# Masked keys from PSUM, stacks in runs of parts, and a dimension-major order of queries and keys

## The diff under test

The columns of the query and key weights of one 128-row unit are reordered from head-major to dimension-major by copies of ScalarE (`w_q0`, `w_q2`, `w_k2`), with a wait for the weights in front. The parts in DRAM then have a layout in which a run of parts 0, 1, 2 of one head group is one rectangular piece: a stack is loaded in three pieces of 48, 32 and 16 partitions where it was loaded in six of 16, and the order of the parts in the stacks is changed to fit. In layer 2 the key unit comes first; ScalarE and VectorE each make one half of the masked copies straight from PSUM; all splits of layer 2 are on GpSimd; the second query and key units are computed between the row maxima. `head` is made on VectorE from the identity.

```diff
-Q_PARTS = (0, 0, 0, 1, 1, 2)
-K_PARTS = (0, 1, 2, 0, 1, 0)
+Q_PARTS = (0, 1, 2, 0, 1, 0)
+K_PARTS = (2, 1, 0, 1, 0, 0)
+RUNS = ((0, 3), (3, 2), (5, 1))
...
+        w_q0 = Kg[:].bitcast(F32).rearrange("p (c n) -> p c n", c=DC)
+        w_q2, w_k2 = (t.rearrange("p (c n) -> p c n", c=DC) for t in (Kg[:].bitcast(F32), OT[:, 0:DC * D]))
...
-        d_gq = dram("d_gq", (3, D, T), BF16)
+        d_gq = dram("d_gq", (2, 3 * P, T), BF16)
...
-                def parts(t, d, order):
-                    for r, part in enumerate(order):
-                        load(t[:].bitcast(BF16)[r * HD:(r + 1) * HD, o:o + GH * T].rearrange("p (h t) -> p h t", h=GH),
-                             d[part, rows, :].rearrange("(h d) t -> d h t", d=HD), s)
+                def parts(t, d, first):
+                    for row, count in RUNS:
+                        rows = d[g // 2, first(count) * P:(first(count) + count) * P, :].rearrange("(p h) t -> p h t", h=2 * GH)
+                        load(t[:].bitcast(BF16)[row * HD:(row + count) * HD, o:o + GH * T].rearrange("p (h t) -> p h t", h=GH),
+                             rows[:, heads, :], s)
...
-            for u in range(4):
-                n = 3 + u
-                if u == 0:
-                    sp.wait_ge(split_done, n)
-                else:
-                    sp.wait_ge(late_split_done, u)
+            for u, n in enumerate((4, 3, 5, 6)):
+                sp.wait_ge(late_split_done, u + 1)
...
-            for u in (1, 2, 3):
+            for u, n in enumerate((4, 3, 5, 6)):
                 pool.wait_ge(a_drained, A["xnT2"] + u + 1)
-                for k in (1, 2, 3):
-                    split_step(3 + u, k, late_split_done)
+                for k in range(0 if n == 4 else 1, 4):
+                    split_step(n, k, late_split_done)
...
             std(1)
+            act.wait_ge(w0b_in, 16 * N_W0B)
+            for c in range(DC):
+                by_head = w_qkv0[:, c, 0:D].rearrange("p (u h d) -> p u d h", u=2, d=HD)
+                op = act.activation(w_q0[:, c, :].rearrange("p (u d h) -> p u d h", u=2, d=HD), by_head, ACT.Copy)
+            op.then_inc(by_dimension, 1)
             copy_units([xnT[:, c, :] for c in range(DC)])
...
-            for u in range(4):
-                v, b = split_place(3 + u)
+            for unit in (4, 3, 5, 6):
+                v = split_place(unit)[0]
                 src = take()
-                act.activation(b[:, 0], src, ACT.Copy).then_inc(part0_cut, 1)
+                if unit == 4:
+                    act.wait_ge(head_ready, 1)
+                    for h in range(GH):
+                        act.activation(masked_keys(h)[:, 0:HALF], src[:, 0:HALF], ACT.Copy,
+                                       scale=head[:, h:h + 1]).then_inc(keys_masked, 1)
+                    act.wait_ge(keys_masked, 2 * GH)
+                else:
+                    act.activation(stored_part(unit, 0), src, ACT.Copy).then_inc(part0_cut, 1)
                 act.activation(v, src, ACT.Copy).then_inc(a_drained, 1)
...
-            split(3, A["xnT2"] + 1)
-            dve.wait_ge(part0_cut, 2)
-            dve.wait_ge(head_ready, 1)
+            dve.wait_ge(a_filled, A["xnT2"] + 1)
             for h in range(GH):
-                dve.tensor_scalar(masked_keys(h), split_place(4)[1][:, 0], head[:, h:h + 1], None,
+                dve.tensor_scalar(masked_keys(h)[:, HALF:T], psA[:, A["xnT2"] % 2, HALF:T], head[:, h:h + 1], None,
                                   ALU.mult).then_inc(keys_masked, 1)
...
-                        if k == 3:
-                            last_keys = a_unit()
-                        if k in (3, 8):
-                            features(cols(w_qkv2, 3 * P, 4 * P), normed, halves=(k // 8,), dst=last_keys)
-                        if k >= 13 and k % 3 == 1 and k < 13 + 3 * NT:
-                            value_tile((k - 13) // 3)
+                        if k in (3, 10):
+                            second = a_unit()
+                        if k in (3, 7, 10, 14):
+                            features(cols((w_q2, w_k2)[k // 10], P, 2 * P), normed, halves=(int(k in (7, 14)),), dst=second)
+                        if k >= 18 and k % 2 == 0 and k < 18 + 2 * NT:
+                            value_tile((k - 18) // 2)
...
-            for m in (0, 2, 1):
-                features(cols(w_qkv2, m * P, (m + 1) * P), normed)
+            pe.wait_ge(by_dimension, 2)
+            for w in (w_k2, w_q2):
+                features(cols(w, 0, P), normed)
             attention(GROUPS[2])
```

More of the change, by code:

```diff
@@ L389, in split_place, with stored_part @@
                     Pr[:, b + T:b + 2560].bitcast(BF16).rearrange("p (s t) -> p s t", s=3))
+        w_q0 = Kg[:].bitcast(F32).rearrange("p (c n) -> p c n", c=DC)
+        w_q2, w_k2 = (t.rearrange("p (c n) -> p c n", c=DC) for t in (Kg[:].bitcast(F32), OT[:, 0:DC * D]))
+        def stored_part(u, k):
+            return split_place(u)[1][:, 2 - k if u in (4, 6) else k]
         def nope_place(u):
@@ L431, in build @@
         d_kn = dram("d_kn", (2, D, T), F32)
-        d_gq = dram("d_gq", (3, D, T), BF16)
-        d_q2 = dram("d_q2", (3, D, T), BF16)
-        d_k2 = dram("d_k2", (3, D, T), BF16)
+        d_gq = dram("d_gq", (2, 3 * P, T), BF16)
+        d_q2 = dram("d_q2", (2, 3 * P, T), BF16)
+        d_k2 = dram("d_k2", (2, 3 * P, T), BF16)
         d_cb = dram("d_cb", (E, T), F32)
@@ L604, in build @@
         part0_cut, keys_masked, head_ready = sem("part0_cut"), sem("keys_masked"), sem("head_ready")
+        by_dimension = sem("by_dimension")
         max_ready, mrow_in = sem("max_ready"), sem("mrow_in")
@@ L616, in build @@
         gated, cum_ready, y3_ready, stored = sem("gated"), sem("cum_ready"), sem("y3_ready"), sem("stored")
-        MLA_DMAS, REST_DMAS, SHARED_DMAS, STACK_DMAS = 3, 6, len(Q_PARTS), len(Q_PARTS) + len(K_PARTS) + 1
+        MLA_DMAS, REST_DMAS, SHARED_DMAS, STACK_DMAS = 3, 6, len(RUNS), 2 * len(RUNS) + 1
         N_KR, N_KR2, N_FIRST, N_FIRST_REST = 2, 1, 4, 5 * GH
@@ L678, in load_stack @@
                 s = shared_in[(i // 2) % 2] if is_shared(i) else stack_in[i % 4]
-                o, rows = stack_place(i), slice(g * GH * HD, (g + 1) * GH * HD)
-                def parts(t, d, order):
-                    for r, part in enumerate(order):
-                        load(t[:].bitcast(BF16)[r * HD:(r + 1) * HD, o:o + GH * T].rearrange("p (h t) -> p h t", h=GH),
-                             d[part, rows, :].rearrange("(h d) t -> d h t", d=HD), s)
-                parts(Qs, d_gq if i < 2 * NG else d_q2, Q_PARTS)
+                o, heads = stack_place(i), slice(g % 2 * GH, (g % 2 + 1) * GH)
+                def parts(t, d, first):
[3 more added lines that the diff above has]
+                             rows[:, heads, :], s)
+                parts(Qs, d_gq if i < 2 * NG else d_q2, lambda count: 0)
                 if i >= 2 * NG:
-                    parts(Ks, d_k2, K_PARTS)
+                    parts(Ks, d_k2, lambda count: 3 - count)
                     load(Ks[:].bitcast(BF16)[STACK:STACK + 1, o:o + GH * T], ins["c_ones4b"].bitcast(BF16), s)
@@ L728, in _ @@
             sp.wait_ge(split_done, 1)
-            load(d_gq[:, tile_cols(0), :].rearrange("s d t -> d s t"), split_place(0)[1], split_stored[0])
+            load(d_gq[0].rearrange("(s d) t -> d s t", s=3), split_place(0)[1], split_stored[0])
             for u in (1, 3):
@@ L740, in _ @@
                     sp.wait_ge(split_done, 2)
-                    load(d_gq[:, tile_cols(1), :].rearrange("s d t -> d s t"), split_place(1)[1], split_stored[1])
+                    load(d_gq[1].rearrange("(s d) t -> d s t", s=3), split_place(1)[1], split_stored[1])
                 if is_mla(i) and i < 2 * NG - 2:
@@ L795, in _ @@
             load(su[:, 0:4 * DC], ins["b3"], w3_in)
-            for u in range(4):
-                n = 3 + u
-                if u == 0:
-                    sp.wait_ge(split_done, n)
-                else:
-                    sp.wait_ge(late_split_done, u)
-                load((d_q2, d_k2)[u % 2][:, tile_cols(u // 2), :].rearrange("s d t -> d s t"),
-                     split_place(n)[1], split_stored[n % 3])
+            for u, n in enumerate((4, 3, 5, 6)):
+                sp.wait_ge(late_split_done, u + 1)
+                load((d_q2, d_k2)[(n + 1) % 2][u // 2].rearrange("(s d) t -> d s t", s=3), split_place(n)[1], split_stored[n % 3])
                 if u == 1:
@@ L860, in _ @@
             pool.memset(otmp[:], 0.0).then_inc(spare_ready, 1)
[L861 to L865, removed]
             link(pool.memset(Vg[:], 0.0))
@@ L909, in split_step @@
             def split_step(u, k, done=split_done):
-                v, b = split_place(u)
+                v, part = split_place(u)[0], [stored_part(u, n) for n in range(3)]
                 if k == 0:
-                    link(pool.tensor_copy(b[:, 0], v))
+                    link(pool.tensor_copy(part[0], v))
                 elif k == 1:
```

(48 more changed lines are left out.)

## The program it belongs to

```python
# layer 0, second branch: 16 query heads of 16, one key and value chosen per token by a gate
qkv = x @ W_qkv.T
q, k, v = jnp.split(qkv, 3, axis=-1)
k_shared = jnp.einsum('bth,bthd->btd', indicator, k)
v_shared = jnp.einsum('bth,bthd->btd', gating_top1, v)
att = jnp.einsum('bhqd,bkd->bhqk', q, k_shared) * (1.0 / math.sqrt(hd))
y = softmax(causal(att)) @ v_shared
...
# layer 2: ordinary causal attention, 16 heads of 16
q, k, v = jnp.split(jnp.einsum('bsh,oh->bso', x, w_qkv), 3, axis=-1)
scores = jnp.einsum('bhqd,bhkd->bhqk', q, k) * hd ** (-0.5)
out = softmax(causal(scores)) @ v
return out @ w_out.T
```

## Where the time went without the edit

| what | value |
|---|---|
| time, median of 3 runs | 916.07 us (912.64 to 919.23) |
| profiled execution | 915.74 us, span 914.0 us |
| granted TensorE clock, mean | 0.967 |
| TensorE, VectorE, ScalarE, GpSimd busy | 90%, 62%, 42%, 26% |
| DMA moved | 64.99 MB, 35585 packets |
| chain that ended last, by engine | PE 66%, DVE 18%, ACT 6%, issue 3%, SPq 3%, POOL 2%, DMA 2% |

### Its profile

One profiled execution on the slowest core, in us unless ns is written; L12 is line 12 of the kernel. 1 busy time (PEld: TensorE's weight loads), 2 busy tenths in 40 slices (PEclk: granted clock), 3 DMA queues, 4 the chain that ended last, 5 costly groups with the idle time before them and its releaser, 6 DMA issues.

```text
span 914.0 us, 12060 instructions
## 1 busy us (share of the span) xinstructions
PE 824.8 (90%) x4833; PEld 491.4 (54%) x4835; DVE 563.4 (62%) x1000; ACT 388.4 (42%) x481; POOL 238.4 (26%) x215
## 2 busy tenths in 40 slices
PE   8989999899899999996899997858999889989997
PEld 3554553454355435444478793523343248888776
DVE  4987657784876678216543454848776545965552
ACT  3731454446444545563423403134554854510240
POOL 4641222421132114513322101501111236720110
PEclk9989999999999999998989998979999999999999
DMA  6473169416532850204000003779000052000001
GB/s 190 87 245 72 47 146 145 116 47 110 99 82 79 135 141 1 79 1 141 22 1 1 1 1 130 146 120 118 2 2 1 3 195 94 0 1 1 1 0 47
DMA packets 35585, 64.99 MB, mean 71 GB/s; under 512 B 6165, under 2 KB 14909, under 8 KB 35461
## 3 DMA queue, kind: packets, MB, share of 16 engines
q1 hardware_dynamic: 34952, 64.08, 30.1%
q10 hardware_dynamic: 576, 0.13, 0.1%
HBM read 44.35 MB, written 16.29 MB: 66 GB/s over the span
## 4 chain that ended last, share of the span: by engine, by line
PE 66%; DVE 18%; ACT 6%; issue 3%; SPq 3%; POOL 2%; DMA 2%; ACTq 0%; DVEq 0%; POOLq 0%
PE psD L1860 12%; PE psO L2000 11%; PE psA L1860 10%; PE psD L1945 9%; PE psA L1963 8%; DVE mx L1420 8%; PE psO L1860 7%; PE psA L1962 3%; SPq L627 3%; ACT Pr L1100 2%; PE psD L1947 2%; DVE hid_low L1756 1%; PE psD L2014 1%; PE psA L1893 1%; DVE Qs L1541 1%
## 5 line engine op out<-in xcount | busy, mean ns | idle before, releaser
L1420 DVE TENSOR_REDUCE mx<-psD 128x1 f32<-128x512 f32 (+3 forms) x419 | 259.3, 657 | 95.8 <-PE psD L1947 70.5
L1100 ACT ACTIVATE Pr<-psA 128x1024 f32<-128x1024 f32 (+3 forms) x192 | 161.7, 865 | 174.7 <-PE psA L1963 174.3
L935 POOL TENSOR_SCALAR_AFFINE_SELECT Pr<-Pr 128x512 f32<-128x512 f32 x96 | 61.0, 635 | 372.1 <-ACT Pr L1100 296.6
L1105 ACT ACTIVATE Pr<-psA 128x1024 f32<-128x1024 f32 (+3 forms) x96 | 63.6, 703 | 59.9 <-PE psA L1963 59.7
L2000 PE MATMUL psO<-Pr,Vh 128*32 128x512 f32 (+3 forms) x768 | 80.8, 500 | 3.1 <-POOL Pr L935 2.6
L1962 PE MATMUL psA<-Qr,Kr 128*128 128x512 f32 (+3 forms) x192 | 74.7, 403 | 0.7 <-ACT xnT L1045 0.7
L1947 PE MATMUL psD<-maskq,identb 128*128 128x128 bf16 x354 | 70.5, 224 | 0.1
L1963 PE MATMUL psA<-Qr,Kr 113*128 113x512 f32 (+3 forms) x192 | 65.5, 347 | 0.0
L1945 PE MATMUL psD<-Kg,Qs 96*128 96x512 bf16 (+3 forms) x192 | 54.5, 332 | 7.8 <-DVE mx L1420 4.9
L1963 PE MATMUL psA<-Qs,Ks 97*128 97x512 bf16 (+3 forms) x192 | 46.3, 334 | 12.3 <-issue 8.3
L1945 PE MATMUL psD<-Kr,Qr 80*128 80x512 bf16 (+3 forms) x166 | 50.8, 348 | 7.0 <-DVE mx L1420 6.1
(11 more groups left out here) (433 smaller groups left out, 1696.3 us busy)
## 6 DMA issues: line engine op xcount, KB each, us to landing
Qr<-d_qr SPq DMA_DIRECT2D x18, 512.0 KB, 12.3
d_qr<-WB SPq DMA_DIRECT2D x9, 512.0 KB, 3.2
Pr<-d_cb SPq DMA_DIRECT2D x8, 512.0 KB, 7.7
Qs<-d_gq SPq DMA_DIRECT2D x24, 128.0 KB, 4.1
Qs<-d_q SPq DMA_DIRECT2D x24, 128.0 KB
Ks<-d_k SPq DMA_DIRECT2D x24, 128.0 KB
Qr<-d_qn SPq DMA_DIRECT2D x18, 128.0 KB, 7.3
Kr<-d_kn SPq DMA_DIRECT2D x18, 128.0 KB, 7.9
```

The costliest lines, as they stand in the source:

```text
L935: pool.affine_select(out=block_, in_=block_, pattern=[[0, GH], [1, P]], compare_op=ALU.is_ge, fill=0.0, base=0, channel_multiplier=-1).the ...
L1100: act.activation(place[:, h, q0:T], src[:, q0:T], ACT.Exp, scale=score_scale(i)).then_inc(a_drained, 1)
L1105: act.activation(place[:, h:h + 2, q0:T], src[:, :, q0 - HALF:HALF], ACT.Exp, scale=score_scale(i)).then_inc(a_drained, 1)
L1420: dve.tensor_reduce(mx[:, j, part, h0:h0 + nh], src, AX, ALU.max).then_inc(d_drained, 1)
```

## Measured

Change in run time: +0.51%.

The changed kernel takes 922.43 us (median of 20 runs, 914.87 to 924.99); the kernel before took 916.11 us in 20 runs of the same session (910.43 to 924.47). The ratio is 1.0051, with a 95% interval of 1.003 to 1.0073: half a per cent slower, some 4.7 us by the ratio, 6.3 us between the medians. The profiled execution took 922.43 us with a span of 920.7 us and a mean granted clock of 0.957 (before 914.0 us and 0.967).

The account below looks back on a forecast made before the run. TensorE is busy for 90% of the span, but the change was said to act where something else holds the chain of waits: the start and layer 2's entry. 916 + 7 - 5 = 918 us, range 910 to 926 us.

Parts of the forecast that it names:

- A start 5.9 us late, and up to 2 us from the clock, +7 in all: Kernel start: xnT copies wait for the last weights, some 5.9 us late; idle TensorE's clock adds up to 2; counted +7.
- Masks done 6.6 us sooner: Layer 2 entry: masked key copies, by halves from PSUM on two engines, let the row maxima start 6.6 us earlier.
- One more projection among the maxima, about 3 us: Layer 2: the row maxima carry one more TensorE projection, estimated at about 3 us at VectorE's pace.
- Stacks 4 us later, made good by fewer and larger pieces: Layer 2: later splits on GpSimd start the stacks some 4 us later; fewer, larger pieces should make that good.
- 5 us back at the first scores: Layer 2 entry: the first scores, at 607.84 us before, were expected to come 5 us sooner.
- strongest slower case: Late splits hold stores and stacks, layer 2 gains nothing, start costs 9 us: 926 us; slower by over 1% given 0.17.

## Review

### Why the prediction was right, and what it missed

The main cause of the measured outcome is one wait. ScalarE waits for the weights that land last before it copies xnT, the transposed input of layer 0, out of PSUM, and everything at the start of the kernel is computed from xnT. With that wait alone put into the kernel before, it took 0.54% longer (interval 0.17% to 0.90%), about 5 us, where the whole change made it 0.51% slower. With the reordering copies moved behind the next piece of ScalarE's work, where the weights have landed, the changed kernel went from 922.43 to 915.59 us, 0.14% under the kernel before (interval 0.40% under to 0.11% over).

Point by point:

- **A start 5.9 us late, and up to 2 us from the clock, +7 in all.** Right in mechanism and nearly in size. The first copies of xnT came 5.4 us late, and in second traces of both kernels the first products 5.9 us; the two reordering copies took 1.15 us where 0.8 had been put. A store 40 us further on was 6.2 us late, the clock included: the eight products behind the 7.07 us of idle TensorE took 5.17 us in place of 3.70. In time the wait cost 0.54% of the kernel (5 us) without the rest of the change, and with it 0.65% (6 us), 6.8 us by the medians. That nothing behind would absorb it was nearly right: of 6.85 us at the next eight products (26.51 against 19.66) 6.2 were left.
- **Masks done 6.6 us sooner** (the copies of the first keys with the other heads' rows set to 0). Right: the maxima start 11.0 us after layer 2's first product on the mean of four traces, 17.2 with the old order on three, 6.2 us less.
- **One more projection among the maxima, about 3 us.** Not seen in this size: the maxima took 26.2 us against 25.6 to 26.4. But the two are not alike: with the old order TensorE waits 4.5 us for the masks, and its mean granted clock over the maxima was 0.91 to 0.93; with the new order it was 1.00. What the projection costs at the same clock, no run shows.
- **Stacks 4 us later, made good by fewer and larger pieces** (a stack holds the parts of the queries and keys of four heads, 1.5 MB). Right: on the mean of the traces they are issued 25.5 us after the layer's first product, 21.8 with the old order, and the pieces do make it good: loaded in six pieces again, with the copies late, the kernel took 920.26 us in place of 915.59, and the first scores came 51.9 us after the first product in place of 46.0 and 48.0.
- **5 us back at the first scores.** This term was mis-sized. Its own parts, 6.6 us sooner less 3, give 3.6 and not 5. The profiled pair shows 5.2, but that pair is lucky: over three traces of the old order and four of the new one it is 49.8 against 47.0 us, 2.8 us. What was overlooked is what the row of maxima, which TensorE needs for the scores, waits for. It is a transfer of 8 KB, and it stands behind the second group's stack. Maxima that are done sooner, with stacks that start later, meet that stack earlier in its transfer: from the transposed maxima to the first scores it takes 9.1 to 10.3 us, with the old order 5.0 to 8.6. With the second stack issued behind the row, the row landed 1.9 us after its issue in place of 7.9, and the first scores came 39.6 us after the first product; with only the last store behind the row it stayed at 7.9. So it was probably not the masks that gave the 2.8 us. In every trace but the one with the second stack held back, the first scores come 13.4 to 16.4 us after the last piece of that stack is issued. That issue stands 31.4 to 32.4 us after the layer's first product with the new order, 34.2 to 34.8 with the old one, and 38.5 with the early masks and six pieces. The new order has it 2.6 us sooner, with the pieces to thank for it. No run has the larger pieces with the old masks, so this last step is argued from positions and not shown.

The sum, +7 - 5, came to 918 us, a loss of 2 us where 4.7 (by the ratio) to 6.3 us (by the medians) were measured; the range held the measured 922.43. (Its strongest slower case, 916 and 9, is 925 and not 926.) With the terms as measured it is about 5 to 7 us for the wait less 0.3 to 1.3 us for all the rest (0.03% and 0.14% of the kernel), so the lateness at the start is nearly all that is left.

One thing stays open. The traces give the rest of the change 2.8 us at layer 2's entry, the runs only 0.3 to 1.3 us. From the first scores to the end the new order of layer 2 took 311.7, 314.8, 311.7 and 311.5 us in its four traces (two of them with the copies moved), the old one 306.2, 311.4 and 310.0. That is some 3 us more on the mean and would take the whole gain, but two traces of the unaltered kernel before differ by 5 us there, so it is not shown to come from the change. Two parts of it are steady. From the first scores to the expert logits the new order took 75.6 to 75.7 us, the old one 74.9 to 75.4. And around the first scores, where TensorE waits for the row, its clock is low for longer: what the granted clock lacked of 1.00, summed over stretches of 2 us, comes to 6.8 us in all four traces of the new order, to 5.1, 5.1 and 3.4 with the old. The mean granted clock over the runs was 0.961 for the kernel before (29 runs), 0.959 with the copies moved (12), and 0.957 for the changed kernel (20).

### What to carry to other kernels

A wait put in front of an instruction holds everything behind it on that engine's queue: before a copy of weights goes to an engine at the start, see in the timeline when the weights land and which instruction of that engine feeds the others, and put the copy behind it, where the engine idles anyway. When a stage is made to finish sooner, look at what its result needs next: here a transfer of 8 KB, issued behind a load of 1.5 MB on another queue, landed only about when that load did (in the changed kernel the products that need the load waited for its last piece until 0.4 us after the first that need the small transfer), and an earlier issue only lengthened its wait. And compare more than one pair of traces before a stage's gain is believed: here it was 5.2 us in one pair and 2.8 on the mean.

### What the runs showed of the hardware

- A transfer of 8 KB on ScalarE's queue took 1.9 us with the DMA engines nearly idle (busy share 0.03), 4.7 and 5.0 us in layer 0 beside the end of other loads, and 7.9 us behind the load of a stack of 1.5 MB on SyncE's queue: the other queue was no way past it. The Trainium skill, page "DMA: Bandwidth & Descriptors", section "Queues, rings and completion order", says that a queue of ScalarE and one of SyncE are rings on the same sixteen engines, and that a transfer's semaphore increment lands only after every earlier write of that engine, across its queues. The traces agree with it, 7.9 us against 1.9.
- Of the four masked copies of 128x1024 bfloat16 from SBUF, the first, begun at 567.45, took 0.48 us, and the other three, beside GpSimd's splits from 567.80 on, 1.25 to 2.36 us; taken from PSUM, four of 128x512 took 0.74 us each, while GpSimd did nothing. No run isolated the reason. The Trainium skill, page "SBUF — State Buffer", section "SBUF: two separate sides", says that VectorE, for some forms of its instructions, and GpSimd share one pair of SBUF ports, which one of them holds for a whole instruction; 0.48 us without GpSimd and 1.25 to 2.36 beside it is what that would give.
- In 7.07 us without work at the start TensorE's granted clock fell from 1.00 to 0.50, its lower level of 1.2 GHz (mean 0.71 from 16 to 20 us, 0.50 from 20 to 24 us); in the kernel before, with 1.16 us without work, it stayed at 1.00 from 16 to 24 us.
